# Eight preloaded weight arrays, ten kept packets of unread matmuls and new step orders in a four-layer sandwich kernel

**Profiler page.** How to read it: one execution, slowest core, us unless ns; L and a number is a source line. 1 busy time by engine, 2 the same in 40 slices (tenths; PEclk the granted TensorE clock), 3 DMA queues, 4 the chain that set the end, 5 groups by cost and what they waited for, 6 DMA issues and landing times.

```text
span 550.1 us, 9313 instructions
## 1 busy us (share of the span) xinstructions
PE 484.6 (88%) x3046; PEld 319.1 (58%) x3046; DVE 425.5 (77%) x1015; ACT 348.2 (63%) x713; POOL 225.4 (41%) x380
## 2 busy tenths in 40 slices
...
GB/s 228 198 2 0 1 59 70 101 31 155 69 113 97 79 25 129 41 149 115 79 131 95 19 133 38 121 146 76 114 95 38 42 54 99 110 120 76 20 1 76
DMA packets 143869, 46.03 MB, mean 84 GB/s; under 512 B 138066, under 2 KB 140516, under 8 KB 143844
## 3 DMA queue, kind: packets, MB, share of 16 engines
...
## 4 chain that ended last, share of the span: by engine, by line
PE 49%; DVE 24%; ACT 11%; issue 7%; DMA 5%; POOL 2%; SPq 0%; POOLq 0%; DVEq 0%; ACTq 0%
PE ps_S L693 18%; PE ps_T L693 11%; PE ps_T L820 5%; PE ps_F L693 4%; DVE nmax L1506 4%; PE ps_T L824 3%; PE ps_F L761 3%; ACT r L1094 2%; DVE xn_f L1375 2%; DMA pT<-p_part 2%; DVE p_part L1491 2%; DVE r L1533 2%; PE ps_T L741 2%; DVE st_l L1346 2%; ACT pr L1084 2%
## 5 line engine op out<-in xcount | busy, mean ns | idle before, releaser
L693 PE MATMUL ps_S<-xT_a,gT 128*128 128x512 f16 x384 | 87.4, 379 | 2.6 <-ACT pr L1044 2.5
L693 PE MATMUL ps_S<-xT_b,t_fc 128*128 128x512 f16 x256 | 65.8, 379 | 7.4 <-ACT pr L1084 5.3
L693 PEld LDWEIGHTS ps_S<-xT_a,gT 128*128 128x128 f16 x384 | 36.3, 98 | 48.0 <-ACT pr L1044 7.2
L820 PE MATMUL ps_T<-vv,pT 128*128 128x256 f16 x512 | 61.3, 273 | 2.8 <-DVE xb L1392 2.5
L693 PE MATMUL ps_T<-t_pr,r 128*128 128x256 f16 x512 | 57.2, 273 | 0.3
L820 PEld LDWEIGHTS ps_T<-vv,pT 128*128 128x128 f16 x512 | 49.5, 98 | 13.3 <-DVE xb L1392 3.6
L693 PEld LDWEIGHTS ps_T<-t_pr,r 128*128 128x128 f16 x512 | 49.8, 98 | 7.9 <-DVE r L1533 1.1
L1044 ACT ACTIVATE pr<-ps_S,nmax,c_qk 128x1024 f32<-128x1024 f32 x32 | 38.4, 1201 | 18.6 <-DVE nmax L1509 16.3
L693 PEld LDWEIGHTS ps_S<-xT_b,t_fc 128*128 128x128 f16 x256 | 23.8, 97 | 38.4 <-ACT pr L1084 7.3
L1590 POOL TENSOR_TENSOR ve_ay<-power_ay,eps_ay 128x2 f32<-128x2 f32 x16 | 7.6, 477 | 92.3 <-ACT xn_b L966 92.3
L1506 DVE TENSOR_REDUCE nmax<-ps_S 128x1 f32<-128x1024 f32 x32 | 39.0, 1218 | 6.0 <-PE ps_S L693 5.8
...
## 6 DMA issues: line engine op xcount, KB each, us to landing
...
pT<-p_part SPq DMA_TRANSPOSE x64, 3.3
xT_f<-xn_f SPq DMA_TRANSPOSE x32, 3.1
...
```

Source lines behind the costliest of these rows:

```text
L693: last = pe.matmul(dst, lhsT, rhs, start=(n == 0), stop=(n == len(terms) - 1))
L820: pe.matmul(out, pT[:, j % 2, HI, q, :], vv[:, r, q, :], start=(q == 0 and r == HI), stop=False)
```

**Old kernel.**

| quantity | value |
| --- | --- |
| three runs, median | 549.65 us |
| profiled execution, its own time | 551.93 us |
| its span | 550.1 us |
| mean granted TensorE clock | 0.942 of full speed |
| PE busy | 484.6 us (88%) |
| DVE busy | 425.5 us (77%) |
| ACT busy | 348.2 us (63%) |
| POOL busy | 225.4 us (41%) |

**Computes.**

```python
x = x + ln(ssm(ln(x)))      # state space: x@WB.T+bB, softplus(x@Wd.T+bd), cumprod, cumsum, @Wo.T+bo
x = x + ln(ffn0(ln(x)))     # x@W.T + b + (x@V_r)@C.T
x = x + ln(attn(ln(x)))     # softmax((x wq.T)(x wk.T).T / 4) (x wv.T), transposed reshape, @wo.T
x = x + ln(ffn1(ln(x)))     # ternary w_fc plus gate*(x@v.T@fast_b.T@u.T), relu squared, ternary w_proj
```

**Patch.** The host builds eight contiguous arrays in the layout that SBUF holds: the transposes of the state-space output weight, of the rank-32 factors, of the FFN weight and of the value and output weights are made there, as is the permutation of the output weight. Each array is loaded by one DMA from SyncE, eight in place of 22 on SyncE and ScalarE. On TensorE `wo_T`, `rank_T`, `o_T` and the transposing half of `lin` and `qk_v` go; `lin` keeps the product of the rank-32 factors. VectorE adds the loaded weight to that product while it sums it (`lin_center`), and `o_perm` goes. ScalarE scales the state-space output weight in place (`wo_scale`). `l0_warm` is unchanged in size and number and is placed elsewhere. All step lists are put in new orders; in `DVE_FIRST`, `delta` to `xs` now stand ahead of `pr_sign` and `fc_sign`. The loop and last lists hold the same steps as before in another order; of these one is shown.

```diff
 PE_FIRST = steps("""
-    ssm_T.0 wo_T.0 l0_warm.0 rank_T.0 lin.0 qk_v.0 o_T.0 l0_proj.0 u_T.0 l0_proj.1 l0_warm.1 l0_warm.2 v_T.0
-    big_T.0 l0_warm.3 u_fast.0 big_B.0 fc_T.0 fc_T.1 pr_T.0 l0_warm.4 pr_T.1 pr_scales.0 u_sum.0 l0_out.0
-    l0_out.1 h_T.0 l0_out.2 l0_warm.5 l0_warm.6 l0_out.3 l0_warm.7 f0_out.0 f0_out.1 f0_out.2 h_B.0 l0_warm.8
-    l0_warm.9 f0_out.3 G.0 G.1 V.0 V.1
+    ssm_T.0 lin.0 l0_warm.0 l0_warm.1 l0_warm.2 l0_proj.0 l0_proj.1 qk.0 u_T.0 l0_warm.3 v_T.0 big_T.0 u_fast.0
+    l0_warm.4 l0_out.0 l0_warm.5 l0_out.1 big_B.0 fc_T.0 l0_out.2 fc_T.1 pr_T.0 pr_T.1 l0_warm.6 l0_out.3
+    f0_out.0 l0_warm.7 pr_scales.0 u_sum.0 f0_out.1 f0_out.2 f0_out.3 h_T.0 l0_warm.8 h_B.0 l0_warm.9 G.0 G.1
+    V.0 V.1
 """)
...
 PE_STEPS = steps("""
-    scores.0 scores.1 scores.2 scores.3 pv.0 scores.4 pv.1 l0_proj.0 scores.5 l0_proj.1 scores.6 wo.0 scores.7
-    pv.2 pv.3 pv.4 wo.1 pv.5 l0_out.0 l0_out.1 wo.2 pv.6 l0_out.2 pv.7 l0_out.3 low.0 wo.3 f0_out.0 fc.0
-    f0_out.1 fc.1 fc.2 f0_out.2 low.1 fc.3 f0_out.3 fc.4 fc.5 fc.6 fc.7 proj.0 proj.1 proj.2 proj.3 G.0 G.1 V.0
-    V.1
+    scores.0 scores.1 scores.2 scores.3 pv.0 scores.4 l0_proj.0 pv.1 scores.5 wo.0 l0_proj.1 scores.6 pv.2 pv.3
+    pv.4 scores.7 wo.1 l0_out.0 l0_out.1 pv.5 l0_out.2 wo.2 l0_out.3 pv.6 pv.7 low.0 wo.3 f0_out.0 fc.0 fc.1
+    f0_out.1 fc.2 f0_out.2 low.1 f0_out.3 fc.3 fc.4 fc.5 fc.6 fc.7 proj.0 proj.1 proj.2 proj.3 G.0 G.1 V.0 V.1
 """)
...
 ACT_FIRST = steps("""
-    w_wo.0 w_lin.0 l0_hi.0 l0_hi.1 softplus_A.0 ssm_T.0 w_hi.0 wo_T.0 l0_hi.2 rank_T.0 l0_hi.3 fc_sums.0 lin.0
-    qk_v.0 o_T.0 l0_proj.0 u_T.0 l0_proj.1 abs.0 pr_sums.0 exp.0 ln.0 v_T.0 u_fast.0 dA.0 ct.0 fc_T.0 w_hi.1
-    fc_T.1 pr_T.0 pr_T.1 l0_out.0 pr_scales.0 l0_out.1 u_sum.0 l0_out.2 f0_hi.0 w_hi.2 f0_hi.1 l0_out.3 f0_hi.2
-    f0_out.0 f0_hi.3 f0_out.1 f0_out.2 a_hi.0 f0_out.3 w_hi.3 a_hi.1 a_hi.2 w_hi.4 a_hi.3 G.0 G.1 V.0 V.1
+    softplus_A.0 l0_hi.0 l0_hi.1 pr_sums.0 l0_hi.2 ssm_T.0 l0_hi.3 w_hi.0 lin.0 fc_sums.0 l0_proj.0 l0_proj.1
+    abs.0 wo_scale.0 exp.0 qk.0 ln.0 u_T.0 v_T.0 dA.0 ct.0 u_fast.0 l0_out.0 fc_T.0 l0_out.1 fc_T.1 w_hi.1
+    f0_hi.0 w_hi.2 pr_T.0 l0_out.2 w_hi.3 l0_out.3 f0_hi.1 f0_hi.2 f0_out.0 pr_T.1 f0_hi.3 f0_out.1 f0_out.2
+    pr_scales.0 u_sum.0 a_hi.0 f0_out.3 a_hi.1 a_hi.2 w_hi.4 a_hi.3 G.0 G.1 V.0 V.1
 """)
...
 DVE_FIRST = steps("""
-    l0_stat.0 l0_stat.1 l0_stat.2 ssm_norm.0 l0_lo.0 take.0 l0_stat.3 A_coef.0 l0_lo.1 wo_center.0 l0_lo.2
-    w_lo.0 l0_lo.3 o_perm.0 v_norm.0 b_center.0 fc_scale.0 u_gate.0 lin_center.0 o_center.0 biggest.0 fc_sign.0
-    pr_scale.0 delta.0 big_diag.0 scales.0 cum.0 pr_sign.0 num.0 rden.0 z.0 s.0 w.0 xs.0 u_parts.0 h_bound.0
-    l0_res.0 v_parts.0 f0_stat.0 l0_res.1 f0_stat.1 f0_lo.0 l0_res.2 f0_stat.2 f0_lo.1 w_lo.1 h_one.0 f0_lo.2
-    l0_res.3 f0_stat.3 f0_res.0 f0_lo.3 a_stat.0 f0_res.1 a_stat.1 f0_res.2 a_lo.0 h_scale.0 a_stat.2 f0_res.3
-    a_stat.3 a_lo.1 a_lo.2 w_lo.2 a_lo.3 w_lo.3 w_lo.4 G.0 G.1 V.0 V.1
+    l0_stat.0 l0_stat.1 A_coef.0 l0_lo.0 b_center.0 ssm_norm.0 l0_stat.2 l0_stat.3 l0_lo.1 o_center.0 l0_lo.2
+    w_lo.0 l0_lo.3 fc_scale.0 v_norm.0 take.0 u_gate.0 pr_scale.0 lin_center.0 delta.0 cum.0 num.0 wo_center.0
+    biggest.0 big_diag.0 rden.0 z.0 s.0 w.0 xs.0 pr_sign.0 fc_sign.0 l0_res.0 f0_stat.0 scales.0 w_lo.1 f0_lo.0
+    l0_res.1 f0_stat.1 l0_res.2 f0_stat.2 l0_res.3 f0_lo.1 f0_stat.3 f0_lo.2 u_parts.0 f0_res.0 f0_lo.3 a_stat.0
+    w_lo.2 f0_res.1 f0_res.2 a_stat.1 a_stat.2 a_lo.0 f0_res.3 a_stat.3 a_lo.1 h_bound.0 a_lo.2 a_lo.3 h_one.0
+    w_lo.3 v_parts.0 w_lo.4 h_scale.0 G.0 G.1 V.0 V.1
 """)
...
 SP_FIRST = steps("""
-    w_ssm.0 w_o.0 w_low.0 w_v.0 w_fc.0 w_qk.0 l0_tr.0 l0_tr.1 l0_tr.2 l0_tr.3 w_pr.0 f0_tr.0 f0_tr.1 f0_tr.2
-    f0_tr.3 a_tr.0 a_tr.1 a_tr.2 a_tr.3 load.0
+    w_ssm.0 w_small.0 w_pr.0 w_vo.0 w_lin.0 w_fc.0 l0_tr.0 w_wo.0 l0_tr.1 l0_tr.2 l0_tr.3 w_qk.0 f0_tr.0 f0_tr.1
+    f0_tr.2 f0_tr.3 a_tr.0 load.0 a_tr.1 a_tr.2 a_tr.3
 """)
...
-PREP = steps("""ssm_T.0 wo_T.0 rank_T.0 lin.0 qk_v.0 o_T.0 u_T.0 v_T.0 u_fast.0 fc_T.0 fc_T.1 pr_T.0 pr_T.1 pr_scales.0
-                u_sum.0""")
-
-
-def sandwich_kernel(nc, x, A_log, WB, bB, WC, bC, Wd, bd, Wo, bo, W, b_, V_r, C, wq, wk, wv, wo,
-                    fast_b, w_fc, w_proj, u, v, gate, out):
+PREP = steps("ssm_T.0 lin.0 qk.0 u_T.0 v_T.0 u_fast.0 fc_T.0 fc_T.1 pr_T.0 pr_T.1 pr_scales.0 u_sum.0")
...
+def sandwich_kernel(nc, x, ssm, wo_rows, small, lin, qk, vo, fc, pr_w, out):
...
+        m_in = sb("m_in", [P, AT_U + FB * r16])
+        s_in = sb("s_in", [R, 4 * D + r16])
+        n_ssm, b_ssm, n_a, n_gate = (m_in[:, 0:D], m_in[:, AT_BIAS:AT_BIAS + 1], m_in[:, AT_A:AT_A + 1],
+                                     m_in[:, AT_GATE:AT_GATE + 1])
+        n_u = m_in[:, AT_U:AT_U + FB * r16].rearrange("p (f r) -> p f r", f=FB)
+        vrT, cT, n_vl, n_b0, n_fb = (s_in[:, 0:D], s_in[:, D:2 * D], s_in[0:r16, 2 * D:3 * D],
+                                     s_in[0:1, 3 * D:4 * D], s_in[0:r16, 4 * D:4 * D + r16])
...
-        f_lin, f_qk, f_v, f_o = (pr[:, i // 2, (i % 2) * 512:(i % 2 + 1) * 512].rearrange("p (k d) -> p k d", k=2)
-                                 for i in range(4))
+        f_lin, f_qk = (pr[:, 0, i * 512:(i + 1) * 512].rearrange("p (k d) -> p k d", k=2) for i in range(2))
+        f_v, f_o = n_v, n_o
...
-                if step == "w_ssm":
-                    sp.dma_start(n_ssm[0:N, :], WB).then_inc(w_loaded["ssm"], 16)
-                    sp.dma_start(n_ssm[N:P, :], Wd.broadcast_to([N, D])).then_inc(w_loaded["ssm"], 16)
-                    sp.dma_start(b_ssm[0:N, :], col(bB)).then_inc(w_loaded["ssm"], 16)
-                    sp.dma_start(b_ssm[N:P, :], row(bd).broadcast_to([N, 1])).then_inc(w_loaded["ssm"], 16)
-                if step == "w_qk":
-                    sp.dma_start(n_q, blocks(wq)).then_inc(w_loaded["qk"], 16)
-                    sp.dma_start(n_k, blocks(wk)).then_inc(w_loaded["qk"], 16)
-                if step == "w_v":
-                    sp.dma_start(n_v, blocks(wv)).then_inc(w_loaded["v"], 16)
-                if step == "w_o":
-                    sp.dma_start(n_o, blocks(wo)).then_inc(w_loaded["o"], 16)
-                if step == "w_fc":
-                    sp.dma_start(n_fc, blocks(w_fc)).then_inc(w_loaded["fc"], 16)
-                if step == "w_low":
-                    sp.dma_start(n_u[:, :, :], blocks(u)).then_inc(w_loaded["low"], 16)
-                    sp.dma_start(n_vl[:, :], v).then_inc(w_loaded["low"], 16)
-                    sp.dma_start(n_fb[:, :], fast_b).then_inc(w_loaded["low"], 16)
-                    sp.dma_start(n_gate[:, :], gate.broadcast_to([P, 1])).then_inc(w_loaded["low"], 16)
-                if step == "w_pr":
-                    sp.dma_start(n_pr, blocks(w_proj)).then_inc(w_loaded["pr"], 16)
+                for step_, o, i, s in (("w_ssm", m_in[:, :], ssm, "ssm"), ("w_wo", wo_ssm[:, :], wo_rows, "wo"),
+                                       ("w_small", s_in[:, :], small, "small"), ("w_lin", n_lin, lin, "lin"),
+                                       ("w_qk", xb[:, 0:4, :], qk, "qk"), ("w_vo", xb[:, 4:8, :], vo, "vo"),
+                                       ("w_fc", n_fc, fc, "fc"), ("w_pr", n_pr, pr_w, "pr")):
+                    if step == step_:
+                        sp.dma_start(o, i).then_inc(w_loaded[s], 16)
...
-                if step == "wo_T":
-
-                    pe.wait_ge(w_loaded["wo"], 64)
+                if step == "lin":
+
+                    pe.wait_ge(w_loaded["small"], 16)
                     bank = prep_bank(s)
                     for k in range(KD):
-                        last = pe.transpose(bank[0:N, 0, k * P:(k + 1) * P], n_wo[:, k, :], ident[:, :])
-                if step == "rank_T":
-
-                    pe.wait_ge(w_loaded["lin"], 64)
-                    bank = prep_bank(s)
-                    for k in range(KD):
-                        pe.transpose(bank[0:R, 0, k * P:(k + 1) * P], n_vr[:, k, :], ident[:, :])
-                        last = pe.transpose(bank[0:R, 1, k * P:(k + 1) * P], n_c[:, k, :], ident[:, :])
-                if step == "lin":
-
-                    bank = prep_bank(s)
-                    pe.wait_ge(prep_ev, PREP.index(("rank_T", 0)) + 1)
-                    for k in range(KD):
-                        for o in range(KD):
-                            dst = bank[:, 0, k * D + o * P:k * D + (o + 1) * P]
-                            pe.matmul(dst, n_lin[:, o, k * P:(k + 1) * P], ident[:, :], start=True, stop=False)
-                            last = pe.matmul(dst, vrT[:, k * P:(k + 1) * P], cT[:, o * P:(o + 1) * P], start=False,
-                                             stop=True)
-                if step == "qk_v":
-
-                    pe.wait_ge(w_loaded["qk"], 32)
-                    pe.wait_ge(w_loaded["v"], 16)
+                        last = pe.matmul(bank[:, 0, k * D:(k + 1) * D], vrT[:, k * P:(k + 1) * P], cT[:, :],
```

(137 more changed lines are left out.)

105 lines of the change are left out of this document (39 added, 66 removed).

**Predicted.** The prediction took the first stage, a chain through all engines before attention of batch 0 at 98.87 us, as what the change shortens, with TensorE filling the loop bodies. 549.65 - 13 + 2 was rounded to 538 us, range 529 to 547.

**After the run.** Slower: a run takes 2.2% more time than it did.

The kernel takes 562.59 us (median of four runs, 558.55 to 563.48) against 549.48 us before; the ratio is 1.022, with a 95% interval of 1.0166 to 1.0274. Run again on another occasion, unaltered, it took 557.76 us (554.99 to 562.22) against 551.06 us (546.92 to 554.08), a ratio of 1.016 (1.0068 to 1.0252; the means of all its runs give 1.0135). Ratios are of means, without runs that took over 1.5% more than the fastest of their kernel, so they can differ a little from the quotient of the medians. On that occasion the runs of both kernels spread over some 7 us, and one of the experiments is about that.

What follows compares the result with a forecast made beforehand.

Steps and rivals of the forecast that it cites:

- `delta`: State-space step on VectorE in the first stage: to come near 28 us, about 9 us earlier than 36.75 us.
- the new loop orders: TensorE's loop bodies: same work in new orders, counted as nothing, with a few microseconds of doubt either way.
- the first stage: Everything before attention of batch 0: its first residual to come near 50 us, 13 us earlier than 63.28 us.
- the removed transposes: First stage on TensorE: with less rank-product work, `l0_proj` no longer stands behind some 10 us of weight work.
- the earlier state-space chain: First stage on VectorE: the chain runs without `fc_sign` (3.17 us) and `pr_sign`, which return just ahead of the first residual.
- the rank products: First stage on TensorE: more than half of those in `lin` go, another 3.2 us together.
- what was given back: Between first residual and attention (35.6 us): weight work formerly done earlier falls here, charged at 2 us.
- The way out on the other side: Slower case: first stage wins only 3 us, three bodies lose 2.5 us each, 554 us; chance of slower 0.07.

**Why the prediction was wrong.**

**Failed: the new loop orders, counted as nothing.** The prediction took the same matmuls, in bodies that were already filled to 114.40 of 120 us, to need the same time in any order, with a doubt of a few microseconds; and it foresaw a faster kernel, 538 us. This is the main cause of the measured outcome: the new loop and last orders alone, put into the kernel before, took it from 549.56 to 563.53 us, 14.0 us; taken out of the changed kernel, they left it at 540.27 us. A body grew from 112.25 to 117.96 us. That the engine was so full was a reason to worry, not a reason for calm: a body had only 5.6 us of idle time in 112, and of what it lost 3.3 us were waits that the new order opened.

**What the order does.** TensorE multiplies the state-space result of the next batch into a body of attention. The old order of TensorE bridged VectorE's long chain to that result with a probability product. In the new order it waits 1.63 us for the result and 1.17 us for a VectorE step that now stands behind other work. In the second wait the granted clock falls from 1.00 to 0.50, where it stays for some 6 us, and sixteen matmuls that need 1.91 us take 3.59. Of the second body's 5.7 us, 2.4 are more busy time, at the lower clock, and 3.3 are more idle time. With unread matmuls in these two waits, the clock stayed at 1.00 in the second and third bodies, the bodies were 2.2 to 3.0 us shorter (1.1 to 2.5 us against a second execution of the changed kernel) and the kernel took 554.22 us; with this probability product put back ahead and the third state-space product put behind a step of the output projection (`wo.2`), the waits moved two steps on (1.89 and 1.30 us), the clock fell there and the body stayed at 118.1 us. So the loss is not in the place of that one product. Which of the moved steps it would take to mend it is open: the old order had probability products ahead of the later state-space products too, and putting them all back was not tried. The Trainium skill says in "TensorE: Matmul & The Clock Gate", Part 1, that the clock is gated by how busy TensorE has recently been, at 1.2 GHz when idle and 2.4 GHz when busy; the trace agrees, with 0.50 after the waits and 1.00 once they were filled.

**Held, in mechanism and nearly in size: the first stage.** The prediction said that the removed transposes and the earlier state-space chain bring the first residual 13 us forward, to 50 us, of which 2 us are given back. The residual came at 51.57 us, and at 50.3 us in a second execution. With the old loop orders the whole kernel took 540.27 us, 9.3 us less than before, beside the 11 forecast (549.65 - 13 + 2 is 538.65, so 539 and not 538). Two terms were off. `delta` came at 31.48 us, not at 28: the rank products went from 3.2 to 2.07 us, not to less than half, and three packets of unread matmuls stood ahead of the first projection (with the packets left out and the old loop orders, `delta` came at 28.84 us). And what was given back was more than 2 us: from residual to attention, 35.6 us before, it took 38.9 us with the old loop orders, and 40.3 and 44.7 us in two executions of the changed kernel, 44.7 in the one whose clock was low there.

**Not foreseen: that the first stage varies.** The attention of batch 0 opened at 96.3 us in one execution and at 90.6 us in another of the same kernel; the granted clock between 65 and 70 us was 0.50 in one and 1.00 in the other. The kernel before varies as well: its first stage ended at 98.87 us, and at 96.46 us with the new loop orders behind it. So the first measurement (562.59 us) may have part of the first stage's win missing, and the second (557.76 us against 551.06) more of it: 14.0 us lost and 9.3 won would make 4.7, where 13.1 and 6.7 were measured. That is argued from one profiled execution of each. What sets the clock's choice there is open.

**The way out on the other side was named, with half its weight.** The prediction's slower case had 2.5 us lost in each of three bodies and only 3 us won in the first stage, 554 us, at a chance of 0.07. The traces gave 2.0, 5.7 and 4.7 us lost, 1.6 us more in the last stage, and 2.6 us won. That the win came out small was in part that execution's luck, and the reason given, more of the first stage at the lower clock than before, did not show: its mean granted clock was 0.74, against 0.75 before, and 0.78 in the execution that opened at 90.6 us. The packets of unread matmuls, which filled 20.8 us of the first stage's chain, were no cause: with them left out and the old loop orders, the kernel took 539.67 us, against 540.27 with them.
